# Rows of cumulative sums loaded by broadcast transfers from a DRAM scratch instead of formed by matmuls

### What does this kernel compute?

```python
dA = jnp.swapaxes(dtc, 2, 3) * A[None, None, :, None]
cs = jnp.cumsum(dA, axis=-1)                      # per head, over the tokens of a chunk
seg = cs[..., :, None] - cs[..., None, :]
tri = jnp.tril(jnp.ones((L, L), dtype=bool))
Lmat = jnp.where(tri, jnp.exp(seg), 0.0)
scores = jnp.einsum('bclhn,bcshn->bchls', Cc, Bc) * Lmat
Ydiag = jnp.einsum('bchls,bcshp->bclhp', scores, xdt)
...
yg_g = yg.reshape(Bsz, S, NG, GROUP)
rstd = jax.lax.rsqrt(jnp.mean(jnp.square(yg_g), axis=-1, keepdims=True) + EPS)
out = (yg_g * rstd).reshape(Bsz, S, INTER) * norm_w
return out @ out_proj_w.T
```

### What does the change do?

The cumulative sums are stored once to a DRAM scratch `cs_out`, and for each half a 512 KB transfer reads eight rows of it on all 128 partitions straight into the decay buffer. The loads for halves 0 and 1 are issued right after the store; later ones stand in SyncE's queue behind the loads that the x tile 2j + 1 follows, and wait for the y products of half j - 2, which read the same buffer. `seg` and `falls` now work in place. `cs_rows`, the cut into parts and the small transfers are gone. At the end, two matmuls of the output projection of group 6 move ahead of the last `turn_y`.

```diff
@@ load_order
+    for j in range(2, HALVES):
+        loads.append((at["x", 2 * j + 1], at["x", 2 * j + 1] + 1, ("rows", j, 0)))
@@ sync
+            def rows_load(j):
+                if j >= 2:
+                    sp.wait_ge(S.y_mm, 2 * j - 2)
+                sp.dma_start(E[j % 2][:, :, :].rearrange("p h t -> p (h t)"),
+                             cs_out[HPH * j:HPH * (j + 1), :].rearrange("h t -> (h t)").unsqueeze(0).broadcast_to([P, HPH * P]))\
+                  .then_inc(rows_in[j % 2], 16)
...
                 if (name, n) == ("x", 5):
-                    sp.wait_ge(S.cs_part, 2 * CPARTS - 1)
-                    for b in range(P // CB):
-                        for part in range(CPARTS):
-                            sp.dma_start(cs_lines[CB * part:CB * (part + 1), b, :], cs_parts[CB * b:CB * (b + 1), part, :])\
-                              .then_inc(S.cs_lined if b else S.cs_first, 16)
+                    sp.wait_ge(S.dt_v, 5)
+                    sp.dma_start(cs_out, cs[:, OWN]).then_inc(S.cs_stored, 16)
+                    sp.wait_ge(S.cs_stored, 16)
+                    for j in range(2):
+                        rows_load(j)
@@ vector
             def seg(j):
-                v.wait_ge(S.cs_mm, 2 * j + 2)
+                v.wait_ge(rows_in[j % 2], 16 * (j // 2 + 1))
+                if j == 0:
+                    v.wait_ge(S.dt_t_done, 3)
                 for h in range(HPH // 2):
-                    ins = v.tensor_scalar(E[j % 2][:, h, :], bank[6][:, P * h:P * (h + 1)],
+                    ins = v.tensor_scalar(E[j % 2][:, h, :], E[j % 2][:, h, :],
                                           cs_t[:, HPH * j + h:HPH * j + h + 1], 0.0, ALU.subtract, ALU.min)
@@ scalar
             def falls(j):
-                a.wait_ge(S.cs_mm, 2 * j + 2)
-                if j >= 2:
-                    a.wait_ge(S.y_mm, 2 * j - 2)
+                a.wait_ge(rows_in[j % 2], 16 * (j // 2 + 1))
                 for h in range(HPH // 2, HPH):
-                    ins = a.activation(E[j % 2][:, h, :], bank[7][:, P * (h - HPH // 2):P * (h - HPH // 2 + 1)], ACT.Relu,
+                    ins = a.activation(E[j % 2][:, h, :], E[j % 2][:, h, :], ACT.Relu,
                                        scale=-1.0, bias=cs_t[:, HPH * j + h:HPH * j + h + 1])
@@ tensor
-            def cs_rows(j):
-                ...
             def y_products(j):
-                pe.wait_ge(S.seg_done, min(j + 2, HALVES))
-                pe.wait_ge(S.falls_done, min(j + 2, HALVES))
-                if j == HALVES - 1:
+                if j:
                     pe.wait_ge(S.y_inside, j)
...
-                    cs_rows(q - 1)
                     turn_half(q - 1)
...
             out_products(GROUPS - 2, 0)
+            out_products(GROUPS - 2, 1, range(2))
             turn_y(GROUPS - 1)
-            out_products(GROUPS - 2, 1)
+            out_products(GROUPS - 2, 1, range(2, 4))
```

More of the change, by code:

```diff
@@ L51 @@
 GC = INTER // GROUPS
-CB, CPARTS = 32, 3
 CPAST = 4
@@ L177, in program @@
         dts, cs = (sb(n, [P, N]) for n in ("dts", "cs"))
[L178 to L181, removed]
+        cs_out = nc.dram_tensor("cs_out", (HEADS, P), F32, kind="Internal").ap()
         past_w = sb("past_w", [P, P])
@@ L223, in program @@
             ones_set dt_a dt_v dt_turned dt_t_done tap conv x_silu bc_tap bc_conv bc_silu cb_mm cb_done
-            cs_part cs_first cs_lined pick_set cs_mm seg_done falls_done exp_done turn_mm xps_done xD_done m_done y_mm yoff_done y_inside y_sum yg_done
+            cs_stored seg_done falls_done exp_done turn_mm xps_done xD_done m_done y_mm yoff_done y_inside y_sum yg_done
             g_silu squared ms_step grstd_done yn_done yT_mm yT_done abs_done thr_step total_mm
@@ L229, in program @@
         whole_in = [sem(f"whole_in{i}") for i in range(WHOLE_RING)]
+        rows_in = [sem(f"rows_in{i}") for i in range(2)]
         s_in = [sem(f"s_in{i}") for i in range(STREAM)]
@@ L369, in _ @@
             sp.dma_start(x[:, :, :], dram["x0"]).then_inc(S.x_in, 16)
+            def rows_load(j):
[4 more added lines that the diff above has]
+                  .then_inc(rows_in[j % 2], 16)
             for i, (name, n, _) in enumerate(load_order(order)):
+                if name == "rows":
+                    rows_load(n)
+                    continue
                 _, came, size = ring_of(name)
@@ L589, in _ @@
             v.wait_ge(S.ident_in, 16)
-            for i in range(CPARTS):
-                rows = slice(CB * i, CB * (i + 1))
-                v.tensor_copy(pick[rows, :], ident[rows, rows]).then_inc(S.pick_set, 1)
             split_upto(0)
@@ L654, in dt_chain @@
                     v.tensor_tensor_scan(cs[:, s], ones[:, :], dta[:, s], 0.0, ALU.mult, ALU.add).then_inc(S.dt_v, 1)
[L656 to L667, removed]
             def dt_past():
@@ L722, in x_tokens @@
             def x_tokens(j):
+                if j >= 2:
+                    v.wait_ge(S.y_inside, j - 1)
                 v.wait_ge(S.turn_mm, 2 * j + 2)
@@ L776, in _ @@
                     dt_chain()
-                    cs_split()
                     dt_past()
@@ L929, in sign @@
                     a.wait_ge(S.dt_v, 6)
-                    a.wait_ge(S.cs_first, 16 * CPARTS)
-                    a.wait_ge(S.cs_lined, 16 * CPARTS * (P // CB - 1))
                 elif i == S13:
@@ L1437, in turn_y, with out_products @@
                     mm.then_inc(S.yT_mm, 1)
-            def out_products(g, half):
+            def out_products(g, half, which=range(4)):
                 pe.wait_ge(S.yT_done, 2 * g + half + 1)
-                for u in range(4 * half, 4 * half + 4):
+                for u in (4 * half + i for i in which):
                     i = 4 * g + u // 2
```

### Where does the old version spend its time?

One profiled execution on the slowest core, in us unless ns is written; L12 is line 12 of the kernel. 1 busy time (PEld: TensorE's weight loads), 2 busy tenths in 40 slices (PEclk: granted clock), 3 DMA queues, 4 the chain that ended last, 5 costly groups with the idle time before them and its releaser, 6 DMA issues.

```text
span 490.7 us, 8244 instructions; the slowest of 8 cores (481.6 to 490.7 us)
## 1 busy us (share of the span) xinstructions
PE 462.5 (94%) x2983; PEld 389.6 (79%) x2983; DVE 371.2 (76%) x687; ACT 347.2 (71%) x579; POOL 251.2 (51%) x143
## 2 busy tenths in 40 slices
PE   7899998999989999999999999999999997979894
PEld 5899856999879899988878879879879775645783
DVE  1777686767679869679879679689879789764594
ACT  2345755423467999999988997888886978667553
POOL 0010050000021669789977886778776876862180
PEclk9899999999999999999999999999999999898999
DMA  7687984999964475777798888789768775446000
GB/s 208 205 253 239 279 220 83 246 255 266 304 238 135 149 237 154 277 208 217 197 280 234 270 261 266 186 246 294 203 191 224 222 283 214 173 137 247 1 1 23
DMA packets 32824, 102.16 MB, mean 208 GB/s; under 512 B 3744, under 2 KB 3872, under 8 KB 32752
## 3 DMA queue, kind: packets, MB, share of 16 engines
q1 hardware_dynamic: 21312, 75.08, 46.7%
q10 hardware_dynamic: 11296, 25.89, 21.8%
q0 software_dynamic: 176, 0.67, 0.7%
HBM read 101.27 MB, written 0.26 MB: 207 GB/s over the span
## 4 chain that ended last, share of the span: by engine, by line
PE 37%; DVE 20%; DMA 17%; ACT 17%; issue 6%; POOL 2%; ACTq 1%; SPq 0%; DVEq 0%; POOLq 0%
DMA raw_ring<-w_B 9%; PE bank L1445 7%; DMA raw_ring<-w_x 6%; PE bank L83 5%; ACT w_hi L899 5%; PE bank L84 5%; PE bank L85 5%; DVE w_lo L512 3%; PE bank L1425 3%; DVE x_conv_and_silu L689 2%; PE bank L1234 2%; DMA raw_ring<-w_tay 2%; PE bank L1314 2%; POOL w_lo L414 2%; PE bank L1421 2%
## 5 line engine op out<-in xcount | busy, mean ns | idle before, releaser
L414 POOL TENSOR_TENSOR w_lo<-raw_ring,w_hi 128x1024 fp32r<-128x1024 f32 x62 | 154.9, 2520 | 133.0 <-DVE w_hi L496 75.4
L83 PE MATMUL bank<-x_turned_hi,w_hi 128*128 128x256 f32 x436 | 125.8, 289 | 4.6 <-DVE x_turned_lo L544 4.6
L84 PE MATMUL bank<-x_turned_lo,w_hi 128*128 128x256 f32 x436 | 124.0, 285 | 0.0
L85 PE MATMUL bank<-x_turned_hi,w_lo 128*128 128x256 f32 x436 | 123.9, 284 | 0.0
L899 ACT ACTIVATE w_hi<-raw_ring 128x1024 fp32r<-128x1024 f32 x75 | 77.5, 1051 | 21.8 <-DMA raw_ring<-w_x 18.3
L689 DVE SCALAR_TENSOR_TENSOR x_conv_and_silu<-bank,par,x_conv_and_silu 128x255 f32<-128x255 f32 (+2 forms) x192 | 77.4, 470 | 20.4 <-ACT x_conv_and_silu L1036 20.4
L83 PEld LDWEIGHTS bank<-x_turned_hi,w_hi 128*128 128x128 f32 x436 | 84.2, 193 | 6.8 <-DVE x_turned_lo L544 5.8
L84 PEld LDWEIGHTS bank<-x_turned_lo,w_hi 128*128 128x128 f32 x436 | 84.2, 193 | 1.0 <-issue 0.2
L85 PEld LDWEIGHTS bank<-x_turned_hi,w_lo 128*128 128x128 f32 x436 | 84.2, 193 | 0.0
L1445 PE MATMUL bank<-whole_ring,y_turned 128*128 128x512 f32 x128 | 58.9, 607 | 0.0
L512 DVE TENSOR_TENSOR w_lo<-raw_ring,w_hi 128x1024 fp32r<-128x1024 f32 (+1 forms) x36 | 48.5, 1348 | 9.7 <-ACT w_hi L899 9.0
(11 more groups left out here) (187 smaller groups left out, 958.0 us busy)
## 6 DMA issues: line engine op xcount, KB each, us to landing
stream<-w_D ACTq DMA_DIRECT2D x48, 512.0 KB, 6.8
raw_ring<-w_x SPq DMA_DIRECT2D x32, 512.0 KB, 5.0
raw_ring<-w_gate SPq DMA_DIRECT2D x32, 512.0 KB, 8.0
whole_ring<-w_out SPq DMA_DIRECT2D x32, 512.0 KB, 7.6
raw_ring<-w_B SPq DMA_DIRECT2D x17, 512.0 KB, 7.2
raw_ring<-w_A SPq DMA_DIRECT2D x15, 512.0 KB, 5.3
whole_ring<-w_bc SPq DMA_DIRECT2D x8, 512.0 KB, 8.5
whole_ring<-w_fuse SPq DMA_DIRECT2D x4, 512.0 KB, 7.0
```

Source lines behind the costliest of these rows:

```text
L83: pe.matmul(out, lh, rh, start=start, stop=False)
L84: pe.matmul(out, lh, rl, start=False, stop=False)
L85: return pe.matmul(out, ll, rh, start=False, stop=stop)
L414: g.tensor_tensor(split_tile(w_lo, *n), wtile(*n), f32(split_tile(w_hi, *n)), ALU.subtract)\
```

### How fast was the old version?

| what | value |
|---|---|
| time, median of 3 runs | 495.77 us (495.63 to 496.18) |
| the profiled execution's own time | 492.58 us |
| its span, slowest of 8 cores (core 5) | 490.7 us |
| TensorE matmul busy (PE) | 462.5 us (94%) |
| VectorE busy (DVE) | 371.2 us (76%) |
| ScalarE busy (ACT) | 347.2 us (71%) |
| GpSimd busy (POOL) | 251.2 us (51%) |
| moved by DMA | 102.16 MB, mean 208 GB/s |
| median from issue to landing, `w_x` / `w_gate` / `w_out`, 512 KB each | 5.0 / 8.0 / 7.6 us |
| chain that ended last, by engine | PE 37%, DVE 20%, DMA 17%, ACT 17% |

### What was predicted before the run?

TensorE was taken to bound the sixteen turns. Roughly half of 9.9 us from the row matmuls and 0.9 us at the end made about 5.8 us, from 495.8 to 490 us, range 484 to 498 us.

### Faster or slower?

The kernel now needs 10.5% more time.

The kernel takes 548.72 us (548.28 to 558.3, 4 runs), the kernel before 495.98 us on the same chip: a ratio of 1.105, 95% interval 1.100 to 1.110, or 52.7 us more. The prediction had 490 us, and its way to the other side ended at 498 us. Times here are medians of all runs of a kernel; one of the four, 558.3 us, fell in a slower state, in which the cores of one die had a granted clock of 0.87 to 0.91 instead of 0.94, and the ratios leave such runs out.

The account below looks back on a forecast made before the run.

Parts of the forecast that it names:

- its way to the other side: Sixteen turns: gate and x tiles land 0.8 us late, losing about 13 us against 10.8 gained, 498 us; chance of slower 0.24.
- I allow a little for that: Subtraction on VectorE, now reading and writing SBUF: its operations may overlap GpSimd's; a little allowed, no size given.
- TensorE bounds the turns: Sixteen turns, 158 to 415 us: TensorE busy all 15.00 us of a slice, VectorE, ScalarE and GpSimd 12 to 13 us.
- 9.9 us of row matmuls gone: Each of sixteen turns: eight row matmuls, 0.62 us of TensorE, are removed, giving back at most 9.9 us in all.
- the slack that was granted them: Gate tiles in SyncE's queue go out about 4 us later; most was called slack, but some turns will wait.
- the held queue and the fuller DMA engines: SyncE's row load waits for y products, ahead of gate tiles; 8.4 MB more loads on DMA engines 0.82 busy.
- half of the 9.9 us: Sixteen turns: TensorE was expected to get back roughly half of the row matmuls' 9.9 us.
- Two out units: Kernel end: two out units of 0.44 us each go into TensorE's 2.49 us wait for VectorE, 0.9 us more gained.
- about 1 us sooner: First turn: the cut into three parts and the twelve small transfers go, perhaps 1 us gained.

### Why was the prediction wrong?

**The main cause: the subtraction on VectorE was held up by GpSimd.** The forecast saw that the subtraction would read and write SBUF and that such operations may overlap GpSimd's, and said "I allow a little for that". This is the step that failed: a term that was left without a size was the largest of all. In the changed kernel, at 548.72 us against 495.98 us, 32 of the 64 operations in place took about 0.28 us, and the other 32 up to 2.45 us; each of these 32 began inside an operation of GpSimd and ended 0.08 to 0.09 us after it. VectorE's busy time rose by 59.3 us. Three runs pin it down. With 64 operations of the same form added to the old kernel, and no loads, the time rose by 63 us, to 557.08 us. With the changed kernel's subtraction given a second source in PSUM, each took 0.33 to 0.35 us and the kernel 506.8 us: about 39 of the 52.7 us lost came back. With its result written to PSUM instead, the operations were as short (0.335 to 0.354 us), though a new wait of TensorE for the exponential kept that kernel at 532.63 us. So in these runs the operation waits for GpSimd when its only source and its result both lie in SBUF, and not when one of them lies in PSUM. The Trainium skill has a rule for it ("SBUF — State Buffer", section "Who interferes with whom"): a `tensor_scalar` can enter a mode that needs a pair of ports shared with GpSimd, and whichever engine starts first keeps the pair for its whole instruction, while an instruction with at most one SBUF input outside that mode does not contend. The trace agrees with both halves: in all 32 cases GpSimd had begun first and VectorE ended just behind it, and the operations with a source or the result in PSUM stayed at 0.33 to 0.35 us.

**The trace of the old kernel already showed it.** Its group scale has the same form, `tensor_scalar` from SBUF to SBUF, 1024 columns. The timeline of that kernel, VectorE and then GpSimd:

```profile
291.31 2.85 DVE L753 TENSOR_SCALAR gate_silu_and_y<-gate_silu_and_y,group_rstd 128x1024 f32<-128x1024 f32 x1
...
328.26 1.76 DVE L753 TENSOR_SCALAR gate_silu_and_y<-gate_silu_and_y,group_rstd 128x1024 f32<-128x1024 f32 x1
```

```profile
327.15 2.32 POOL L396 TENSOR_TENSOR gate_silu_and_y<-gate_silu_and_y 128x512 f32<-128x512 f32 x1
```

The same operation took 1.76 us once and 2.85 us another time. At 328.26 us it started inside GpSimd's operation, which ended at 327.15 + 2.32 = 329.47 us, and it ended 0.55 us later, at 330.02 us. All eight group scales of that trace began inside an operation of GpSimd and ended 0.55 or 0.56 us after it. A length that varies like this, with an end at a fixed distance behind another engine's, is a wait that the profile counts as busy time. GpSimd was busy for 13.2 us of the 15 us from 285 us on in the old kernel, so an estimate from above for 64 more such operations was 64 x 2.4 us, about 150 us, and not "a little".

**How it reached the end.** The forecast held that TensorE bounds the turns, with 12 to 13 of 15 us used on the others. That was true of the old kernel. With about 4 us more per half on VectorE, the operations behind the subtraction came late, and TensorE's gate products waited for them: 40.3 us against 1.1 us. In the stretch looked at closely, the granted clock was 1.00 ahead of TensorE's idle 3.41 us and 0.51, the lower level, behind it; 89 of the 192 gate matmuls took over 0.5 us in the changed kernel, none in the old one, and together they kept TensorE busy for 66.3 us instead of 48.2 us. Waits and slower matmuls make 57.3 us; less the up to 9.9 us of row matmuls gone, that is most of the 56.4 us between the two profiled spans.

**The row loads cost more than the slack that was granted them.** The forecast named the held queue and the fuller DMA engines and expected to lose half of the 9.9 us there. That mechanism exists, and its size was wrong. Added alone to the old kernel, loads and store took it to 517.77 us; about 11 of these 24 us is one wait at the first half that the change does not have, which leaves some 13 us. With the subtraction's second source in PSUM, the changed kernel is still about 13 us above the old one (9 to 17 us), though its row matmuls are gone, so what is left eats up the 9.9 us at most that they gave back and 13 us more; up to 3.7 us of that is the sixteen small matmuls which set the zeros. ScalarE waits 14.9 us for gate tiles there, against 0.2 us in the old kernel. In that kernel, placing the row loads two places later in the queue cut this to 1.1 us, but the waits for x tiles grew from 16.2 to 24.5 us, VectorE waited 10.1 us for rows, and the time was 505.26 us, no different from 506.8 us. That speaks for the 8.4 MB as such, or for a queue with no free place, rather than for this place in it. Fewer bytes or another queue were not tried, so which of the two stays open, as does the share that the lower clock has in it. The two costs do not simply add: alone they are 63 us and 24 us, together with the row matmuls gone 52.7 us. In the change as it was made ScalarE waits only 4.5 us for gate tiles, presumably because longer turns leave them more time to land; no run shows that by itself.

**The small terms.** Two out units were to fill 0.9 us of the 2.49 us in which TensorE waited for VectorE near the end. That size was misread: 0.44 us is one matmul record, and a unit has two, so the two units take 4 x 0.44 us, about 1.8 us (1.96 us in the run with the second source in PSUM). The wait for VectorE is gone in the changed kernel, but TensorE waits 2.73 us for an output weight tile just ahead: nothing was won. The row matmuls' 9.9 us is an upper bound, as the forecast said: the matmul behind them began 0.46 us after the first of the eight, or 8.0 us over all turns. The first half was to start about 1 us sooner; its first subtraction began at 158.8 us before, at 162.5 us after, and at 160.0 us with the second source in PSUM. From the store to the first subtraction it took 8.2 us in the changed kernel, and 5.5 us from the first of the twelve small transfers before, so nothing was gained here either.

**The strongest way to a slower kernel** was said to be late weight tiles, at 498 us. It was the smaller of the two real costs, and the range ended 51 us too low.

### What carries over to other kernels?

Before an operand is moved from PSUM to SBUF, look at which engine will then stand beside it: on VectorE, an operation like this `tensor_scalar`, whose only source and result lie in SBUF, can take as long as GpSimd's operation next to it, 2.4 us instead of 0.34 us here. Look in the old trace for an operation of the same form and at the spread of its durations, not at its mean. Where such an operation can't be moved, a second source in PSUM kept it free here, for one small matmul per half. A second source in SBUF may not: in the old kernel the product of the decay with the scores, two SBUF sources of 1024 columns, took 1.21 us in most turns, but 3.42 us when it began at 321.46 us, just behind a 2.41 us operation of GpSimd that had begun at 321.39 us.

Matmuls that take 0.62 us a turn are a cheap way to broadcast rows; 512 KB a turn on a queue that carries the weights was the dearer one, even where it seemed to have room.

### What was not expected of the hardware?

Four short operations can be held one after the other: they did not wait once and then run together, but the next one was caught by GpSimd's next operation, which had begun 0.04 us before it (348.57 against 348.61 us). Four took 7.27 us beside three operations of GpSimd, and 5.04 and 5.14 us in other turns, where four from PSUM took 1.11 us. GpSimd's weight subtractions were no longer than before (2.52 us on average in both kernels), so nearly the whole price fell on VectorE.

A broadcast load, 512 KB read from one 4 KB row of DRAM onto 128 partitions, landed in 5.1 us (median of the sixteen, 4.2 to 8.5 us), no slower than a weight tile of the same size in that kernel, 5.6 us for x and 6.9 us for gate tiles. In the run with the loads two places later in the queue the loads' median rose to 9.7 us for one of the two buffers.
